# Attention with expert choice: the choice made for eight batches at a time, GpSimd's sum and the statistics in later steps, projection ahead of the masks

## The diff under test

Eight batches' experts are chosen together: the nine steps of `choose` run over 16 blocks of 128 tokens instead of 2. For the first 24 batches one step runs in g = 2 and one in g = 3, over five visits that begin when the eighth batch's logits are in; for the last eight all nine run in g = 3 of the last visit. On DVE `take_project` comes ahead of both halves of `row_max` in g = 0, and `statistics` moves from the end of g = 0 to g = 2. On POOL xb moves from g = 1 to g = 2, behind the logits' bias, and the subtraction of y's mean from g = 0 to g = 3; y gets a second buffer for it. On PE `project` comes ahead of the masks in g = 0. s_done and max_done now count halves: the masks of the first two banks are signalled before those of the other two, and each half of `row_max` waits for its own two banks and signals apart. In the fill the scores are also made by pairs of heads, each pair waiting only for its own two banks; elsewhere all eight score products wait for both halves, as before.

```diff
+    CHOSEN = 8
-        y = sb("y", [P, BLOCKS, D])
+        y = sb("y", [P, 2, BLOCKS, D])
-        hit = sb("hit_b", [P, 2, BLOCKS, E])
-        rest = sb("rest_b", [P, BLOCKS, E])
+        hit = sb("hit_b", [P, 2, CHOSEN * BLOCKS, E])
+        rest = sb("rest_b", [P, CHOSEN * BLOCKS, E])
...
 # POOL
-                    if g == 0 and has(b - 2):
-                        wait(pool, mv_ready, b - 2)
-                        ...
-                    if g == 1 and has(b - 1):
-                        wait_landed(pool, x_landed, b - 1)
-                        ...
                     if g == 2 and has(b + 1):
                         wait(pool, values_taken, b + 1)
...
+                    if g == 2 and has(b - 1):
+                        wait_landed(pool, x_landed, b - 1)
+                        wait(pool, project_taken, b - 2)
+                        pool.tensor_tensor(xb[:], x_sb[:, (b - 1) % 2, :, :], bo_sb[:], ALU.add).then_inc(xb_ready, 1)
+                    if g == 3 and has(b - 2):
+                        wait(pool, mv_ready, b - 2)
+                        for k in range(BLOCKS):
+                            t = (b - 2) * BLOCKS + k
+                            last = pool.tensor_scalar(y_all[:, t, 0:D], y[:, b % 2, k, :], mv_all[:, t, 0:1], None,
+                                                      ALU.subtract)
+                        last.then_inc(y_kept, 1)
...
 # DVE
             def row_max(b, h, half):
-                if half == 0:
-                    wait(dve, s_done, b, GROUPS, h)
-                    if h == 0:
-                        wait(dve, parts_ready, b - 1)
+                dve.wait_ge(s_done, 2 * (GROUPS * b + h) + half + 1)
+                if h == 0 and half == 0:
+                    wait(dve, parts_ready, b - 1)
...
+            def steps_at(b, g):
+
+                c, since = divmod(b - 2 - (CHOSEN - 1), CHOSEN)
+                if b == LAST - 1:
+                    return n // CHOSEN - 1, range(CHOICE_STEPS) if g == GROUPS - 1 else ()
+                if 0 <= c < n // CHOSEN - 1 and g >= 2:
+                    at = 2 * since + g - 2
+                    return c, range(at, min(at + 1, CHOICE_STEPS))
+                return c, ()
...
                     sb_, h = scores_at(b, g)
-                    if has(sb_):
-                        row_max(sb_, h, 0)
                     if g == 0 and has(b - 2):
                         take_project(b - 2)
                     if has(sb_):
+                        row_max(sb_, h, 0)
                         row_max(sb_, h, 1)
-                    if g == 0 and has(b - 2):
-                        statistics(b - 2)
...
-                    for step in CHOICES[g]:
-                        if has(b - 2):
-                            choose(b - 2, step)
+                    if g == 2 and has(b - 2):
+                        statistics(b - 2)
+                    c, steps = steps_at(b, g)
+                    for step in steps:
+                        choose(c, step)
...
 # PE
-                    pe.wait_ge(max_done, GROUPS * b + h)
+                    pe.wait_ge(max_done, 2 * (GROUPS * b + h - 1) + heads_of[-1] // 2 + 1)
...
-                    if has(sb_):
-                        scores(sb_, h)
+                    if has(sb_) and not has(b):
+                        for pair in ((0, 1), (2, 3)):
+                            scores(sb_, h, pair)
+                            causal(pair)
+                    elif has(sb_):
+                        scores(sb_, h, range(GROUP))
                     if has(b):
                         products(b, g, 0)
-                    if has(sb_):
-                        causal(sb_, h)
+                    if g == 0 and has(b - 2):
+                        project(b - 2)
+                    if has(sb_) and has(b):
+                        causal((0, 1))
+                        causal((2, 3))
                     if g == 2 and has(b + 1):
                         turn_shift(b + 1)
-                    if g == 0 and has(b - 2):
-                        project(b - 2)
```

More of the change, by code:

```diff
@@ L351, in router @@
                     [P, BLOCKS, D]), ALU.add).then_inc(router_step, 1)
-            numbers = less_8.rearrange("p (o e) -> p o e", o=1).to_broadcast([P, BLOCKS, E])
+            numbers = less_8.rearrange("p (o e) -> p o e", o=1).to_broadcast([P, CHOSEN * BLOCKS, E])
             def take_low(b):
@@ L363, in row_max @@
             def row_max(b, h, half):
-                if half == 0:
-                    wait(dve, s_done, b, GROUPS, h)
-                    if h == 0:
-                        wait(dve, parts_ready, b - 1)
+                dve.wait_ge(s_done, 2 * (GROUPS * b + h) + half + 1)
+                if h == 0 and half == 0:
+                    wait(dve, parts_ready, b - 1)
                 j = 2 * half
[L369 to L373, removed]
+                v.tensor_reduce(out=neg_max[:, h * GROUP + j:h * GROUP + j + 2, :],
+                                in_=ps_s[:, j:j + 2, 0:L + P].rearrange("p b (c t) -> p b c t", t=P),
+                                axis=AX.X, op=ALU.max, negate=True).then_inc(max_done, 1)
             def make_parts(b):
-                wait(dve, max_done, b, GROUPS, GROUPS - 1)
+                wait(dve, max_done, b, 2 * GROUPS, 2 * GROUPS - 1)
                 v.tensor_tensor(neg_max[:, :, 1], neg_max[:, :, 0], neg_max[:, :, 1], ALU.min).then_inc(joined, 1)
@@ L389, in take_project @@
                 wait(dve, xb_ready, b)
-                wait(dve, y_kept, b - 1)
-                v.tensor_tensor(y[:], wide_bank()[:, :, 0:D], xb[:], ALU.add).then_inc(y_ready, 1)
+                wait(dve, y_kept, b - 2)
+                v.tensor_tensor(y[:, b % 2, :, :], wide_bank()[:, :, 0:D], xb[:], ALU.add).then_inc(y_ready, 1)
                 wait(dve, logits_ready, b)
@@ L398, in statistics @@
                 for k in range(BLOCKS):
-                    last = v.bn_stats(stats[:, k, :], y[:, k, :])
+                    last = v.bn_stats(stats[:, k, :], y[:, b % 2, k, :])
                 last.then_inc(stats_ready, 1)
@@ L409, in take_sums, with choose @@
                 v.reciprocal(rsum[:], raw[:, :, :, HEAD_DIM:]).then_inc(rsum_ready, 1)
-            def choose(b, step):
-                wait(dve, choice_step[step - 1] if step else project_taken, b)
-                at = slice(b * BLOCKS, (b + 1) * BLOCKS)
+            def choose(c, step):
+                if step:
+                    dve.wait_ge(choice_step[step - 1], c + 1)
+                else:
+                    wait(dve, project_taken, (c + 1) * CHOSEN - 1)
+                at = slice(c * CHOSEN * BLOCKS, (c + 1) * CHOSEN * BLOCKS)
                 lg = choice[:, at, 0:E]
@@ L434, in choose @@
                         pick_marked, 1)
-                    wait(dve, pick_marked, b)
+                    dve.wait_ge(pick_marked, c + 1)
                     last = v.scalar_tensor_tensor(rest[:], hit[:, 0, :, :], TAKEN, lg, ALU.mult, ALU.add)
                 last.then_inc(choice_step[step], 1)
-            CHOICES = [[], [], [0, 1, 2, 3, 4], [5, 6, 7, 8]]
+            def steps_at(b, g):
[6 more added lines that the diff above has]
+                return c, ()
             for b in range(FIRST, LAST):
@@ L528, in turn_shift, with scores @@
                 last.then_inc(shift_turned, 1)
-            def scores(b, h):
+            def scores(b, h, heads_of):
                 if h == 0:
@@ L533, in scores @@
                 if GROUPS * b + h:
-                    pe.wait_ge(max_done, GROUPS * b + h)
+                    pe.wait_ge(max_done, 2 * (GROUPS * b + h - 1) + heads_of[-1] // 2 + 1)
                 p = b % DENSE_RING
                 for k in range(BLOCKS - 1, -1, -1):
-                    for j in range(GROUP):
+                    for j in heads_of:
                         rows = slice(QUAD * j, QUAD * (j + 1))
@@ L541, in scores, with causal @@
                            start=k == 1, stop=False)
-            def causal(b, h):
-                for j in range(GROUP):
+            def causal(heads_of):
+                for j in heads_of:
                     last = mm(ps_s[:, j, P:L + P], ident_bf[:], mask_bf[:], start=False, stop=True)
```

9 lines of the change are left out of this document (1 added, 8 removed).

## What the kernel has to compute

```python
x = L0_attn_x
x = _layernorm(x + attention(x, qkv_w, qkv_b, out_w, out_b))   # 16 heads, causal, softmax
# experts: logits = x @ Wg.T; the two largest of 8, softmax weights renormalised
x = _layernorm(x + experts(x, Wg, W1, W2, W3))                 # silu(x W1) * (x W3) @ W2
```

## The kernel as it stood

| | |
|---|---|
| median of 3 runs | 1054.84 us (1053.47 to 1054.96) |
| the profiled execution | 1051.18 us, its span 1049.4 us |
| busy in the span | PE 832.7 us (79%), DVE 662.4 (63%), POOL 554.6 (53%), ACT 489.1 (47%) |
| attention loop | from the start to about 525 us of the span |
| busy between 200 and 300 us | PE 89.38 us, DVE 87.46, ACT 65.16, POOL 52.26 |

### One profiled run, no edit

How to read it: one execution, slowest core, us unless ns; L and a number is a source line. 1 busy time by engine, 2 the same in 40 slices (tenths; PEclk the granted TensorE clock), 3 DMA queues, 4 the chain that set the end, 5 groups by cost and what they waited for, 6 DMA issues and landing times. The chain is left out here.

```text
span 1049.4 us, 22569 instructions
## 1 busy us (share of the span) xinstructions
PE 832.7 (79%) x7658; PEld 627.6 (60%) x7658; DVE 662.4 (63%) x1758; ACT 489.1 (47%) x1150; POOL 554.6 (53%) x719
## 2 busy tenths in 40 slices
PE   4798988898898889898723778787878787777966
PEld 3556555565565556555411777677867786767822
DVE  3568887898888888887397344335434434443535
ACT  1366665666666666666384222222222222322337
POOL 5145554555555555455421556656665666566543
PEclk9999999999999999999656889888988889889988
DMA  4233332333333233431068111111111111111168
GB/s 158 85 100 127 110 108 99 127 106 111 101 127 123 96 113 114 127 100 36 1 213 125 37 43 42 45 43 41 47 43 40 43 46 43 41 43 44 39 202 291
DMA packets 71597, 93.98 MB, mean 90 GB/s; under 512 B 10336, under 2 KB 50016, under 8 KB 71232
## 3 DMA queue, kind: packets, MB, share of 16 engines
q1 hardware_dynamic: 62640, 74.21, 22.8%
q0 software_dynamic: 8704, 17.98, 6.6%
q10 hardware_dynamic: 144, 0.35, 0.1%
HBM read 56.26 MB, written 34.14 MB: 86 GB/s over the span
## 5 line engine op out<-in xcount | busy, mean ns | idle before, releaser
L369 DVE TENSOR_REDUCE neg_max<-ps_s 128x6 f32<-128x768 f32 x256 | 233.3, 943 | 65.8 <-PE ps_s L545 65.7
L234 POOL TENSOR_SCALAR_AFFINE_SELECT probs<-probs 128x512 f32<-128x512 f32 x256 | 163.1, 637 | 193.7 <-ACT probs L305 193.3
L305 ACT ACTIVATE probs<-ps_st 128x768 f32<-128x768 f32 x256 | 207.7, 811 | 113.3 <-PE ps_st L558 110.6
L1092 ACT ACTIVATE act_a<-ps_a 128x352 f32<-128x352 f32 x136 | 63.5, 467 | 300.9 <-remote 152.1
L1073 POOL DMA_INDIRECT picked_rows<-rows_out,pairs x136 | 134.4, 988 | 123.5 <-ACT rows_out L1096 97.6
L1066 POOL DMA_INDIRECT xg<-x_rows,pairs x136 | 132.1, 971 | 79.8 <-issue 40.2
L1130 DVE TENSOR_TENSOR x_low<-ps_xy,x_high 128x128 fp32r<-128x128 f32 x136 | 39.2, 289 | 191.7 <-issue 99.9
L1201 PE MATMUL ps_xy<-w_sb,h_t 128*128 (+1 forms) x816 | 125.2, 293 | 0.9 <-ACT rows_out L1096 0.9
L1201 PEld LDWEIGHTS ps_xy<-w_sb,h_t 128*128 128x128 f32 (+1 forms) x816 | 116.1, 206 | 6.7 <-issue 6.1
L558 PE MATMUL ps_st<-dense 32*128 32x256 f32 (+1 forms) x1024 | 113.1, 298 | 6.3 <-DMA dense<-shift_t 3.8
L575 PE MATMUL ps_o<-probs,v_ext 128*32 128x256 f32 (+1 forms) x2048 | 113.9, 342 | 0.0
(11 more groups left out here) (182 smaller groups left out, 1493.3 us busy)
## 6 DMA issues: line engine op xcount, KB each, us to landing
dense_rows<-split SPq DMA_DIRECT2D x32, 512.0 KB, 2.7
dense<-dense_rows SPq DMA_DIRECT2D x64, 256.0 KB
dense<-dense_rows SPq DMA_DIRECT2D x64, 128.0 KB
pick<-picked_rows SPq DMA_DIRECT2D x16, 512.0 KB, 6.2
x_rows<-y_all SPq DMA_DIRECT2D x8, 520.0 KB, 9.0
xt_sb<-xt SPq DMA_DIRECT2D x32, 128.0 KB, 3.1
x_sb<-x SPq DMA_DIRECT2D x32, 128.0 KB, 2.4
out<-normal SPq DMA_DIRECT2D x16, 256.0 KB
```

Source lines behind the costliest of these rows:

```text
L234: last = pool.affine_select(out=part, in_=part, compare_op=ALU.is_ge, fill=0.0, base=0, pattern=[[0, 2 * BLOCKS], [1, P]], channel_multipl ...
L305: act.activation(probs[:, g, 2 * half:2 * half + 2, 0:L + P], ps_st[:, :, 0:L + P], ACT.Exp, scale=float(HEAD_DIM) ** -0.5).then_inc(exp_d ...
L369: last = v.tensor_reduce(out=neg_max[:, h * GROUP + j:h * GROUP + j + 2, :], in_=ps_s[:, j:j + 2, 0:L + P].rearrange("p b (c t) -> p b c t ...
```

## Forecast, written ahead of the run

Neither PE nor DVE bounds throughout; each quarter has its own last wait. 0.81 us x 29 visits (23.5), plus 5 fill, less 1.2 tail: 27.3 us off, 1027.5 us median; range 1012 to 1046.

## Timing with the edit

The edit saved 2.8% of the run time.

The changed kernel takes 1025.01 us (median of 10 runs, 1017.56 to 1029.81), the kernel before in the same comparison 1054.05 us (10 runs): ratio 0.9721, 95% interval 0.9687 to 0.9755, 29.0 us less. Forecast were 27.3 us and 1027.5 us.

What follows compares the result with a forecast made beforehand.

Steps and rivals of the forecast that it cites:

- The chain of quarters 1 and 2: g = 1 and 2: earlier maxima, rounding at its free price, subtraction ending with the selection at +3.97; gain 0.70 us per visit.
- Quarter 3: g = 3: PE's own products hold it, so statistics and xb's move change nothing; gain 0, bounds -0.3 and +0.15 us.
- The choice at the end: Tail: the last eight batches' choice runs at the very end; 1.2 us slower, bounds 0 and 3.
- The clock case: Rival, chance 0.08: PE's waits drop TensorE to its lower clock, 2.3 us per such visit; 1073 us with 20 visits.
- the 29 visits: Attention loop: 0.81 us less per visit over 29 visits, 23.5 us in all.
- The shift rows: Transfers issued by SP before the products of g = 0: slack stays, with about 0.04 us less; nothing taken in the sum.
- quarter 0: g = 0: with project ahead of the masks, split products stop waiting and DVE comes last; gain 0.11 us, bounds 0 and 0.63.
- the fill: Before the steady visits: pairs let PE prepare one while DVE takes the other; 5 us less, bounds 2 and 10.
- the split of the 0.70: g = 1 and 2: 0.47 us without the halved signal; 0.22 if other POOL work takes xb's place beside the subtraction.
- quarter 2's limit: g = 2: with nothing beside the subtraction, PE's turning, copying and values still hold the gain to about 0.77 us.
- the rival "early": Chance 0.13: subtraction starts ahead of the selection; another 0.07 us per visit, waits for shift rows vanish, 1020 us.
- quarter 1: g = 1: earlier maxima alone give nothing there, because PE's own products last until the next scores.

Runs made afterwards that it cites:

- the selection held: Changed kernel with POOL's second selection of g = 1 waiting until the parts are written; ratio 0.9639 to the kernel before, visit 13.31 us.
- held, with the halved signals only: Kernel before plus masks and maxima signalled in halves and POOL's second selection of g = 1 waiting for the parts; 1015.95 us, ratio 0.9588.

## Afterwards

### Why the prediction came out, and which of its steps failed

**Right.** The chain of quarters 1 and 2, instruction by instruction: join +2.89, rounding free, subtraction caught by the selection, end at +3.98, gain 0.69 for 0.70. Quarter 3 at 3.46, although it gained statistics and xb. The choice at the end: from its first step to `oh` 2.40 us before (524.18 to 526.58) and 3.62 after (496.90 to 500.52), 1.22 more for 1.2; the 1.0 of the table, over a longer stretch, is no check of it, as that stretch was 29.79 us in a kernel with the same order of work there, at another clock. The clock case did not come: the granted clock reads 1.00 in the first 28 of the changed kernel's 29 visits and 0.87 in the last, which took 13.91. It stays a risk of single visits: with the halved signals alone one visit took 18.00 us at a mean of 0.75.

**Near, in part by luck, the 29 visits.** Undisturbed visits give 22.3 us (0.77 x 29), and the one visit of the kernel before at the lower clock another 2.3. Against that, the other disturbed visits cost more: what lies above 13.77 is 6.9 us in all after (406.26 - 29 x 13.77), and before it was 7.5, that is 5.2 without the slow-clocked visit, so 1.7 more. The shift rows, taken at nothing, had 0.6 more of PE's waits. A sum of mine was wrong besides: the low end of the range, 1012, does not follow from the bounds named for it; 1020 less 0.52 x 29 for quarter 0 and less 5 for the fill is 1000.

**Wrong, the split of the 0.70.** I gave 0.47 to xb's move, 0.22 to the earlier maxima, and added them ("Without the halved signal it would be 0.47"; "if another POOL instruction takes xb's place beside the subtraction, 0.22"). The first price is right for xb's move alone in quarter 2. But the two do not add: the halves alone give 0.69, and with them xb's move gives 0.00. The earlier maxima free the *rounding*; then the subtraction meets the selection and xb is behind both. Either edit takes away one of two holds. I had worked out this order for the new kernel only, not for each edit by itself.

**Wrong, quarter 0.** The size was near (0.08 for 0.11), but not the sign of the edit: given the halves, project ahead of the masks costs 0.15 per visit, 4 us over 29. I compared the new order with the old one *without* halves, and so didn't see what the first half of the maxima does while PE makes project.

**Wrong, quarter 2's limit.** "If nothing stands beside it, PE's chain of turning, copying and values still holds it to about 0.77": with nothing beside it, the gain is 0.69 + 0.46 = 1.15. The turning of the heads started 1.72 after the quarter's scores after the change and 1.27 with the selection held; what it waited for was DVE's low part. So the rival "early" was mispriced too, at 0.07 per visit for 0.46, and the waits for the shift rows that it was to end stayed.

**Wrong, quarter 1.** It did gain 0.12, and quarter 2 gained 0.57. I had held that PE's products reach to the next scores anyway; in the changed kernel these products start as late (+2.31), and the next scores start at +3.10. So before the change they were not what came last; by elimination DVE's last maximum, which ended at 211.54 there, 0.15 ahead of the scores, is left, though the profile names no releaser at that place. Matmul ends are modelled, and the next start can lie ahead of them, as here (end at 212.30, next scores at 212.23).

**Right by place, not by cause, the fill.** That 4.1 came for 5 is luck. The upper bound assumed that pairs let PE and DVE take turns at full price. A pair costs PE the time of four heads, and the gain was that of the halved signals.

**The hazard seen, and its bound.** I let up to 0.6 us for expert steps caught by xb stand in quarter 3, as a loss of at most 2 us. With the steps taken by eight none shows in the quarter's median; with small steps it is 0.41 in every undisturbed visit, 12 us over 29 (the ratios, 0.9788 and 0.9721, put it at 7, with overlapping intervals). That is what the choice by eight is worth as long as xb stands in quarter 2; with xb in quarter 1 and small steps (held, with the halved signals only) quarter 3 is 3.46.

### What to carry to other kernels

Before adding the prices of two edits that lift waits from one chain, work out each alone: after the first, the second may lift nothing (xb), or cost (project). When a short DVE instruction takes the length of a POOL instruction beside it, look whether that one has time to wait; one wait that lets the short one go first was worth more here than moving work away. An edit that empties an engine may gain nothing by itself and yet pay for the place that another edit needs.

### What was not expected of the hardware

- A DVE instruction that POOL has caught gets in when that one POOL instruction ends, even if POOL's next has just begun: xb at 212.54, the subtraction through at 212.61. The Trainium skill ("SBUF — State Buffer", Who interferes with whom) says that whoever issues first gets the shared pair for the whole instruction and the other blocks. The rows agree for the order of starts (0.20 when the subtraction is first, 0.65 when it is 0.03 late); the hold is one POOL instruction long here, and does not extend over the next in POOL's queue.
- Score products of two heads take as long as those of four: 0.69 us for four instructions and for eight, in the fill.
- The granted clock does not tell the whole of a product's time: between 16 and 24 us it reads 1.00 in the kernel before, the upper level, and the eight score products take 0.69; in the earlier trace rows they take 0.69 too, where it reads 0.63 (176 to 180 us); in the visits, at 1.00, they take 0.45. What makes the difference in the fill, no run here shows.
- At a start only 0.03 us too late the whole 0.45 is lost, in all 21 visits between 150 and 450 us; the places of both instructions were fixed by chains that repeat to some 0.01 us.
